# Four row chunks of an attention and FFN kernel: normalised later, and turned by DMA transposes instead of TensorE products

### Which function is being tuned?

```python
h = _layernorm(x) * (1 + ca) + sa
q = h @ W_q.T
k = h @ W_k.T
v = h @ W_v.T                      # 16 heads of 64
attn = (q @ k.T) * decay / 8       # decay = gamma[head] ** (t - s), 0 above the diagonal
y = group_norm(attn @ v)           # statistics over a head's 2048 rows and 64 columns
x = x + ga * (y @ W_o.T)
h = _layernorm(x) * (1 + cb) + sb
x = x + gb * ffn(h)                # 1024 -> 64 -> 64 x 16 -> 64 -> 1024
```

### Which lines change?

The statistics of chunks 12 to 15 move from blocks 39, 41, 43 and 45 to blocks 47, 48, 49 and 50, and the step that makes the scale, with the write of `hn`, is one block behind each as before. TensorE's 32 products and ScalarE's four copies for these chunks are gone. In their place the queue of SyncE issues four DMA transposes from `hn` in SBUF to `hT[0]` in SBUF. ScalarE writes `hn` of chunk 14 after the transpose of chunk 12 has landed, and that of chunk 15 after that of chunk 13. The affine keeps its place from block 53 on, but begins there rather than at block 52: two, three and three slices in blocks 53, 54 and 55 in place of two in each of 52 to 55.

```diff
-NORM_AT.update({POS["k", 4, 0] - 1 + 2 * i: 12 + i for i in range(4)})
+NORM_AT.update({POS["v", 4, 0] - 1 + i: 12 + i for i in range(4)})
 SCALE_AT = {n + 1: c for n, c in NORM_AT.items()}
...
-HTURN_AT.update({POS["k", 4, 0] + 3 + 2 * i: (12 + i,) for i in range(4)})
...
-AFFINE_AT.update({POS["k", 4, 0] + 12 + i: (3, 2 * i, 2 * i + 2) for i in range(4)})
+AFFINE_AT.update({53: (3, 0, 2), 54: (3, 2, 5), 55: (3, 5, 8)})
...
+        + [f"s_hT{i}" for i in range(4)]
...
             def affine(g, lo, hi):
-                if lo == 0:
+                if lo == 0 and g < 3:
                     v.wait_ge(S["a_hT"], 4 * (g + 1))
+                elif lo == 0:
+                    for i in range(4):
+                        v.wait_ge(S[f"s_hT{i}"], 16)
...
             def ln_apply(c):
                 sc.wait_ge(S["d_seq"], vm[("rho", c)])
-                if c >= 2:
+                if c >= 14:
+                    sc.wait_ge(S[f"s_hT{c - 14}"], 16)
+                elif c >= 2:
                     sc.wait_ge(S["t_hT"], c - 1)
...
             def turned(c):
-                if c >= 12:
-                    sc.wait_ge(S["t_blk"], POS["v", 3, 1] + 1)
                 sc.wait_ge(S["t_hT"], c + 1)
...
+            for c in range(12, NCH):
+                if c == 12:
+                    s.wait_ge(S["t_blk"], POS["v", 3, 1] + 1)
+                s.wait_ge(S["a_hn"], applied(c))
+                s.dma_start_transpose(
+                    hT[0][:].rearrange("p (d t) -> p d t", d=8)[:, :, 128 * (c - 12):128 * (c - 11)],
+                    hn[c % 2][:]).then_inc(S[f"s_hT{c - 12}"], 16)
...
             def mix(c):
...
-                t.wait_ge(S["a_hT"], 4 * min(g + 3, 4))
+                t.wait_ge(S["a_hT"], 12)
```

### What does the profiler show before the change?

How to read it: one execution, slowest core, us unless ns; L and a number is a source line. 1 busy time by engine, 2 the same in 40 slices (tenths; PEclk the granted TensorE clock), 3 DMA queues, 4 the chain that set the end, 5 groups by cost and what they waited for, 6 DMA issues and landing times.

```text
span 381.8 us, 7901 instructions; the slowest of 8 cores (374.9 to 381.8 us)
## 1 busy us (share of the span) xinstructions
PE 321.7 (84%) x2776; PEld 171.1 (45%) x2818; DVE 256.8 (67%) x548; ACT 162.6 (43%) x252; POOL 67.4 (18%) x116
## 2 busy tenths in 40 slices
PE   0056899799999999999989999998788788999773
PEld 0052445364445556565444545554334244555450
DVE  0386765225788887545786446987699927888695
ACT  1142557561243377442013442345103655777750
POOL 8000049140002222000100004200199000000000
PEclk9999999899999999999999999999999969999865
DMA  7999969999999759300199106960802222599628
GB/s 167 225 170 255 231 164 152 153 163 165 250 172 137 97 66 152 55 3 1 21 149 235 40 2 88 173 185 2 221 0 57 55 55 43 156 249 300 198 79 330
DMA packets 36054, 51.67 MB, mean 135 GB/s; under 512 B 20079, under 2 KB 20335, under 8 KB 35888
## 3 DMA queue, kind: packets, MB, share of 16 engines
q0 software_dynamic: 14416, 27.66, 43.9%
q1 hardware_dynamic: 21024, 22.05, 20.1%
q10 hardware_dynamic: 576, 1.45, 1.6%
HBM read 60.20 MB, written 8.39 MB: 180 GB/s over the span
## 4 chain that ended last, share of the span: by engine, by line
PE 55%; DVE 17%; DMA 10%; issue 7%; ACT 6%; POOL 2%; DVEq 0%; SPq 0%; ACTq 0%; POOLq 0%
PE ps_a L904 25%; PE ps_a L893 12%; DMA wq_sb<-wq 9%; PE ps_b L923 3%; ACT qf L673 2%; PE ps_b L1046 2%; PE psY L971 2%; DMA xa<-x 2%; PE psY L962 2%; DVE lst L281 2%; PE psM L868 2%; DVE lst L282 2%; DVE xa L547 1%; ACT hn L662 1%; DVE nmr L290 1%
## 5 line engine op out<-in xcount | busy, mean ns | idle before, releaser
L893 PE MATMUL ps_a<-hT,wq_sb 128*128 128x512 bf16 x246 | 59.8, 392 | 7.7 <-DVE hT L327 4.5
L904 PE MATMUL ps_a<-wk_sb,hT 128*128 128x512 bf16 x249 | 57.6, 379 | 2.1 <-DVE kt L408 1.4
L904 PE MATMUL ps_a<-wv_sb,hT 128*128 128x512 bf16 x240 | 57.3, 380 | 2.4 <-issue 2.2
L419 DVE TENSOR_TENSOR st<-ps_b,kb_sb 128x512 bf16<-128x512 f32 x64 | 41.1, 684 | 25.5 <-PE ps_b L923 25.4
L893 PEld LDWEIGHTS ps_a<-hT,wq_sb 128*128 128x128 bf16 x256 | 24.8, 100 | 37.7 <-issue 14.7
L730 POOL DMA_DIRECT2D ybf<-wm x40 | 21.6, 563 | 109.4 <-DMA xa<-x 42.4
L632 ACT CAST vt<-ps_a 128x512 bf16<-128x512 f32 x32 | 18.8, 586 | 48.6 <-PE ps_a L904 48.6
L904 PEld LDWEIGHTS ps_a<-wk_sb,hT 128*128 128x128 bf16 x256 | 24.1, 98 | 28.2 <-issue 1.9
L607 ACT COPY kfm<-psM 128x1024 bf16<-128x1024 bf16 x16 | 16.2, 1013 | 43.5 <-PE psM L868 43.5
L904 PEld LDWEIGHTS ps_a<-wv_sb,hT 128*128 128x128 bf16 x256 | 22.6, 98 | 26.1
L408 DVE TENSOR_TENSOR kt<-ps_a,kf_sb 128x512 bf16<-128x512 f32 x32 | 22.0, 688 | 15.5 <-PE ps_a L904 15.1
(11 more groups left out here) (153 smaller groups left out, 462.7 us busy)
## 6 DMA issues: line engine op xcount, KB each, us to landing
ybf<-wm POOLq DMA_DIRECT2D x40, 256.0 KB, 10.4
xa<-x SPq DMA_DIRECT2D x18, 512.0 KB, 9.2
out<-xa SPq DMA_DIRECT2D x8, 512.0 KB, 3.0
wq_sb<-wq POOLq DMA_DIRECT2D x8, 256.0 KB, 31.5
wk_sb<-wk POOLq DMA_DIRECT2D x8, 256.0 KB, 19.0
wv_sb<-wv POOLq DMA_DIRECT2D x8, 256.0 KB, 27.5
wq_sb<-wo POOLq DMA_DIRECT2D x1, 2048.0 KB, 16.2
xa<-x POOLq DMA_DIRECT2D x4, 512.0 KB, 19.9
```

What stands on the lines that cost most here:

```text
L419: done(v.tensor_mul(st[c % 2][:, 1024 * gg + 512 * rnd:1024 * gg + 512 * (rnd + 1)], ps_b[:, 512 * gg:512 * (gg + 1)], mask), ("S", c, rnd))
L893: mm = t.matmul(ps, wq[:, 1024 * h + 128 * dc:1024 * h + 128 * (dc + 1)], hT[c % 3][:, 512 * dc:512 * (dc + 1)], start=(dc == 0), stop=(dc ...
L904: mm = t.matmul(ps, hT[c // 4 % 3][:, 512 * dc + 128 * i:512 * dc + 128 * (i + 1)], w[:, 4096 * h + 512 * dc:4096 * h + 512 * (dc + 1)], s ...
```

### How fast was the old version?

| what | value |
|---|---|
| median of 3 timed runs | 383.31 us (381.07 to 383.85) |
| the profiled execution's own time | 383.35 us |
| its span on the slowest core (core 2) | 381.8 us |
| spans of the eight cores | 374.9 to 381.8 us |
| TensorE busy | 321.7 us (84% of the span) |
| VectorE busy | 256.8 us (67%) |
| ScalarE busy | 162.6 us (43%) |
| chain that ended last: TensorE, VectorE, DMA | 55%, 17%, 10% |
| mean granted TensorE clock, core 2 | 0.963 |
| TensorE idle behind "issue" in front of the v blocks' matmuls, whole span | 2.2 us |

### What was expected?

The prediction took TensorE to set the pace in group 1's k and v blocks. It added 3.0 us of lateness, saved turns counted, and 0.5 us for the affine to 383.3: about 386.8 us, between 382.8 and 390.0.

### Did it help?

Slower: a run takes 1.3% more time than it did.

The changed kernel took 387.19 us (median of 4 runs, 385.56 to 389.55) against 383.42 us for the kernel before, over the same set of runs: a ratio of 1.0126, with a 95% interval of 1.0080 to 1.0172. It is slower: the two medians lie 3.8 us (1.0%) apart, and the ratio says 1.3%, some 4.8 us, with 3.1 to 6.6 us inside its interval.

What follows compares the result with a forecast made beforehand.

Steps and rivals of the forecast that it cites:

- TensorE sets the pace there: Group 1's k and v blocks: the chain of waits runs through TensorE, gaps some 0.16 us; work taken from it shortens the end.
- four turns of 0.45 us: Group 1's k and v blocks: the change takes these turns from TensorE, saving 1.8 us in all.
- the mix of chunk 5 would start 3.0 us late: In the v blocks: this mix starts at 165.9 us instead of 162.9, with the saved TensorE turns already counted.
- The walk: VectorE and ScalarE queues followed from 160.4 us: statistics and scale 2.1, hn write 1.25, copies 1.01, 0.60, 0.59, to 165.9 us.
- the later affine: Block 56: the affine's last slices, moved behind the last mask product, hold this block for 0.5 us more.
- the transposes hold nothing up: Chunks 12 to 15: transposes land in about 3.1 us; chunk 12's has some 6 us, chunk 15's about 3.5 us.
- the lateness is carried to the end: Past block 56: the engines carry the delay to the end, since nothing there waits for a fixed time.
- The sum: Whole kernel: 383.3 + 3.0 + 0.5, about 386.8 us.
- The chances: Whole kernel: 0.08 for faster by over 1%, 0.47 for within 1%, 0.45 for slower by over 1%.
- The strongest case for the other side: VectorE and ScalarE fit the moved work into idle time, delaying no mix; only 1.8 us counts: 381.5 us, no separate chance.

### Why was the prediction right, and where its terms were off?

The main cause of the loss (3.8 us between the medians, 4.8 us by the ratio): the statistics of chunks 12 to 15, and behind them ScalarE's roots and writes of `hn`, were put into the v blocks, where ScalarE's copies of the v blocks release TensorE's mixes. VectorE's two readings of 0.69 us a chunk stand there between the mask products; ScalarE waits for them in order, with the v copies behind; TensorE waits for the v copies. With these readings left out the stretch from the mix of chunk 3 to that of chunk 7 fell from 47.5 us to 44.1 to 44.3 us on most cores (44.2 before the change), and the kernel took 1.0029 times the time before instead of 1.0126. With all this work back in its old places and only the DMA transposes kept, the ratio was 0.9969.

- The prediction said that TensorE sets the pace there, so that four turns of 0.45 us taken from it are worth 1.8 us. Right in kind, off in size both ways. With everything but the transposes back in its old place, the turns brought 1.5 us, all up to the mix of chunk 4 (24.4 us behind that of chunk 3 in place of 25.9): behind one of them TensorE waited for VectorE to make a chunk's scale, 0.34 us before and 0.80 us without the turn. With the statistics left out and `hn` written in 128 of its 1024 columns this wait was gone too, and the same distance was 23.5 us, 2.4 us less. In the changed kernel the new waits ate all of it: 26.3 us.
- It said that the mix of chunk 5 would start 3.0 us late, the turns counted. Measured 2.7 us with a steady clock (0.4 up to the mix of chunk 4, 2.3 from there), up to 3.5 us where the clock fell in this span. It walked the queues forward: the statistics of chunk 15 and the scale of chunk 14 on VectorE, then the write of chunk 14's `hn`, the copies of `psY` and `psKV` and the v copy on ScalarE. On core 5, whose clock held, the profile shows this chain, and TensorE stood idle for 2.22 us until the v copy at its end. On core 3, one of four whose clock fell ahead of this mix, the v copy was done first and the mix waited for a TensorE block at half clock. The walk also named the order of scale and next statistics. With the scale put first, and nothing else changed, the kernel came down to 1.0028 times the time before.
- It said that the later affine costs 0.5 us. Measured 0.54 us: the mixes of chunks 6 and 7 lie 5.81 us apart instead of 5.27, and 5.8 to 5.9 us in every kernel that kept the new affine. With the affine back in its old place, together with all else but the transposes, it was 5.27 us.
- It said that the transposes hold nothing up. True in the changed kernel, where they landed in 3.0 to 5.0 us and no wait ended on them. It is no property of the transposes: at the old blocks they took up to 12 to 21 us, each core's longest, and in the v blocks, with the statistics left out and `hn` written short, they held ScalarE for 0.3 to 1.8 us.
- Taken together, with a steady clock: 44.2 us before, less the 2.4 us that TensorE gains at most, is 41.8 us; the changed kernel's 47.5 us are 5.7 us more. The statistics are worth 3.3 of them, the writes of `hn` 1.5, the affine 0.5; the last 0.4 us were not tried apart. The parts overlap: statistics and writes left out together brought 4.6 us at best, not 4.8.
- It said that the lateness is carried to the end. The distances from the mix of chunk 7 to that of chunk 15 are the same as before to 0.1 us. Behind that mix the cores differ among themselves by up to 6.5 us, before and after alike, so there it is not shown core by core, only in the time of the whole kernel.
- What the sum left out is TensorE's clock. The sum was 3.5 us; with a steady clock it is 3.3 us (47.5 against 44.2). Behind waits of about 2 us the clock fell to 0.50 on six of eight cores of the profiled run, which costs them 0.5 to 1.6 us more. With fourteen more products that nothing reads put into the idle time it stayed at 1.00 and the stretch was 47.4 to 47.5 us on all cores. The total, 386.8 against 387.19 us, came out close without this term, and that is luck in part: the measured interval, 0.8% to 1.7%, is wider than the term. The chances, 0.47 for a change within 1% and 0.45 for slower by over 1%, leaned by a little to the side that didn't come.
- The strongest case for the other side, that VectorE and ScalarE fit the work into their idle time, so that only the turns count, fell: over the whole span ScalarE is 41% busy, but it is the place in its queue, not its idle share, that decided.

### What carries over to other kernels?

Before work is moved into a stage because engines are idle there on average, walk each in-order queue and ask what the moved instruction now stands in front of; here it stood in front of the copies that release the busiest engine. When several chunks go through a chain over two engines, issue the step that releases the other engine ahead of the next chunk's long step: with that order alone the kernel took 1.0028 times the time before instead of 1.0126, and the stretch that changed was 45.7 us instead of 47.5 us with a steady clock. A DMA transpose takes work off TensorE and ScalarE, but what it costs depends on which transfers run when it is issued.

### What did the runs show of the hardware that was not expected?

- An idle time of 2.0 us was followed by a fall of TensorE's granted clock to 0.50 on some cores and not on others, with the same program and the same gaps up to there (2.00 to 2.09 us ahead of the mix of chunk 4 on all eight). The clock fell on four cores of eight behind the wait for the mix of chunk 4, on two more only behind the next wait of 2.2 to 2.3 us, and on two not at all, behind two waits of the same length. A block of eight products then took 3.4 to 3.6 us instead of 1.8.
- A DMA transpose of 128x1024 bf16 from SBUF to SBUF landed in 3.0 us on quiet DMA engines and in up to 21 us among the loads of `wm`, beside another transpose.
- With only the transposes kept and all else in its old place, TensorE stopped for 1.44 us on one core and 3.36 us on another between two products with no wait between them. On these two cores a 16 KB packet of the DMA queue of kind `instruction` ended 0.1 and 1.9 us behind the point of the stop, on the other six 2.0 to 3.4 us ahead of it. A late fetch of instructions is likely, and was not tried apart.
- The load of ScalarE's table ahead of the first root took 1.28 us, and the root began 1.30 us behind its start. The Trainium skill ("ScalarE: Activation LUTs", section "What ACT_TABLE_LOAD costs") has about 1283 ns for the load; the trace agrees. It adds some 1380 ns of draining; here no such time lies between the load and the root.
